# r of the steps with an FFN in high and low parts, epsilon on ScalarE, the denominators' product in halves, output sums in place, and a new order of several engines

**Profiler page.** How to read it: one execution, slowest core, us unless ns; L and a number is a source line. 1 busy time by engine, 2 the same in 40 slices (tenths; PEclk the granted TensorE clock), 3 DMA queues, 4 the chain that set the end, 5 groups by cost and what they waited for, 6 DMA issues and landing times.

```text
span 273.9 us, 7728 instructions
## 1 busy us (share of the span) xinstructions
PE 261.3 (95%) x3035; PEld 197.0 (72%) x3035; DVE 233.0 (85%) x561; ACT 164.9 (60%) x331; POOL 146.4 (53%) x167
## 2 busy tenths in 40 slices
PE   7999999999898999999999999999999999999894
PEld 7867657868675588758886688658875777685763
DVE  6759578979799989898999989997899877999494
ACT  2448696695746965486747965586438820354670
POOL 3545495579683678335833686355533624070542
PEclk9889999999999999999999999999999999999999
DMA  5910220000020022000400020001100020000213
GB/s 166 274 66 1 79 67 15 4 2 0 4 77 2 2 90 67 2 1 7 151 0 2 2 79 1 0 5 41 41 0 4 2 79 2 0 0 0 78 41 116
DMA packets 12180, 10.75 MB, mean 39 GB/s; under 512 B 2288, under 2 KB 12144, under 8 KB 12144
## 3 DMA queue, kind: packets, MB, share of 16 engines
q1 hardware_dynamic: 11392, 9.97, 11.5%
q10 hardware_dynamic: 752, 0.30, 0.4%
HBM read 6.07 MB, written 4.19 MB: 37 GB/s over the span
## 4 chain that ended last, share of the span: by engine, by line
PE 62%; DVE 20%; ACT 10%; issue 5%; POOL 2%; DVEq 0%; POOLq 0%; ACTq 0%
PE ps_x L514 7%; PE ps_x L529 7%; PE ps_x L536 6%; PE ps_x L418 5%; PE ps_z L485 5%; PE ps_y L501 4%; PE ps_y L506 4%; PE ps_x L567 4%; DVE xk L1184 4%; PE ps_z L589 3%; DVE stats L1053 3%; DVE qf L1089 2%; PE ps_x L522 2%; ACT eq L844 2%; PE ps_x L571 2%
## 5 line engine op out<-in xcount | busy, mean ns | idle before, releaser
L1125 DVE TENSOR_TENSOR probs<-ps_z,causal 128x1024 f32<-128x1024 f32 x32 | 38.7, 1210 | 2.5 <-PE ps_z L485 2.2
L276 POOL TENSOR_TENSOR xb_tok<-x_in,beta_bc 128x1024 f32<-128x1024 f32 x8 | 19.5, 2443 | 20.7 <-DVE x_tok L1169 20.7
L514 PE MATMUL ps_x<-wo_sb,oT 128*128 128x256 f32 x128 | 30.0, 382 | 0.0
L299 POOL TENSOR_TENSOR out_tok<-tanh_r,x_tok 128x512 f32<-128x512 f32 x14 | 18.3, 1315 | 20.1 <-DVE tanh_r L1197 19.8
L284 POOL TENSOR_TENSOR prod<-qf,ksum 128x1024 f32<-128x1024 f32 x7 | 16.5, 2363 | 23.4 <-DVE ksum L1098 23.4
L269 POOL TENSOR_TENSOR abo_tok<-a_tok,bo_bc 128x1024 f32<-128x1024 f32 x8 | 19.1, 2382 | 15.0 <-DVE prod L1118 6.0
L514 PEld LDWEIGHTS ps_x<-wo_sb,oT 128*128 128x128 f32 x128 | 23.4, 190 | 3.6 <-issue 0.5
L485 PE MATMUL ps_z<-qf,kfT 32*128 32x128 f32 x512 | 23.3, 296 | 1.9 <-ACT rden_bc L824 1.1
L229 POOL TENSOR_TENSOR rstd<-rstd,neg_half 128x4 f32<-128x4 f32 x23 | 23.9, 1038 | 1.8
L485 PEld LDWEIGHTS ps_z<-qf,kfT 32*128 32x128 f32 x512 | 17.2, 185 | 7.5 <-issue 3.2
L501 PE MATMUL ps_y<-qf,state 32*32 32x128 f32 x512 | 20.5, 274 | 1.0 <-DVE oT L1137 0.4
(11 more groups left out here) (184 smaller groups left out, 668.1 us busy)
## 6 DMA issues: line engine op xcount, KB each, us to landing
x_in<-in_L_attn_x_dram SPq DMA_DIRECT2D x8, 512.0 KB, 4.2
out_dram<-out_tok SPq DMA_DIRECT2D x16, 256.0 KB, 2.1
xr<-in_L_attn_Wq_dram ACTq DMA_DIRECT2D x1, 256.0 KB, 4.2
xk<-in_L_ffn_W_r_dram SPq DMA_DIRECT2D x1, 256.0 KB, 5.1
xk<-in_L_ffn_W_k_dram SPq DMA_DIRECT2D x1, 256.0 KB, 5.3
xr<-in_L_ffn_W_v_dram SPq DMA_DIRECT2D x1, 256.0 KB, 5.6
wo_sb<-in_L_attn_Wo_dram SPq DMA_DIRECT2D x4, 64.0 KB, 4.9
bo_bc<-in_L_attn_bo_dram SPq DMA_DIRECT2D x1, 128.0 KB, 5.3
```

Of the source, the lines that this page charges most:

```text
L276: PL.tensor_tensor(xb_tok[n % 2][:], x_in[n % XBUF][:], beta_bc[:].unsqueeze(1).to_broadcast([P, NB, D]), ALU.add).then_inc(s_xb, 1)
L299: PL.tensor_tensor(out_tok[:, 2 * i:2 * i + 2, :], tanh_r[:, i].rearrange("p (b d) -> p b d", b=2), x2_tok[m % 3][:, 2 * i:2 * i + 2, :], ...
L514: last = mm(bk_[:, (b % 2) * D:(b % 2 + 1) * D], oT[m % 2][:, a, b, :], wo_sb[:, a, :], start=(a == 0), stop=(a == 1))
L1125: V.tensor_tensor(probs[b % 2][:].rearrange("p g (r s) -> p g r s", s=HALF), ps_z[:, :, 0:2 * P].rearrange("p g (r s) -> p g r s", s=HALF) ...
```

**Timings so far.**

- median of 3 runs: 274.37 us (274.16 to 275.07)
- profiled execution, its time and its span: 275.64 us, span 273.9 us
- TensorE matmul, share of the span busy: 95%
- VectorE: 85%
- ScalarE: 60%
- GpSimd: 53%
- mean granted TensorE clock: 0.994
- chain that ended last: PE 62%, DVE 20%, ACT 10%, issue 5%, POOL 2%

**Task.**

```python
def feat(x): return elu(x) + 1
a = layernorm(x)
q, k, v = a @ Wq + bq, (a @ Wk + bk) @ Wc @ We, (a @ Wv + bv) @ Wc @ We   # 16, 4 and 4 heads of 16
qf, kf = feat(q), feat(k)
num = einsum('bhsf,bhsfd->bhsd', qf, cumsum(kf x v, axis=s))
den = einsum('bhsf,bhsf->bhs', qf, cumsum(kf, axis=s)) + 1e-6
y = a + (num / den) @ Wo + bo
x2 = x + layernorm(y) * gamma + beta
z = layernorm(x2); zp = z shifted by one token
xr, xk = mu_r * z + (1 - mu_r) * zp, mu_k * z + (1 - mu_k) * zp
out = x2 + sigmoid(xr @ W_r.T) * (square(relu(xk @ W_k.T)) @ W_v.T)
```

**Patch.**

- r of the full steps becomes three products of parts (`mix_r_parts`, `high_xr`, `low_xr`), with tiles of their own for xr's parts; v of chunk 6 in the finale too, and the queries of chunk 1.
- The exponential of the keys is taken of min(k, 0), by a ReLU and an Exp on ScalarE; VectorE's min goes. The epsilon of the denominators is added on ScalarE in the full steps, on VectorE before.
- GpSimd forms the product of qf and ksum in two halves, `prod` shares its tile with `eq`, and TensorE waits for each half.
- The output sum is written over `x2_tok` and stored from there; `out_tok` goes.
- Orders: the rounding of wq, the normalisation of chunk 1 (now on ScalarE) and the keys of step 0 come at other places; beta is added one step earlier for chunk 2; the finale takes the last residual, its norm and z in halves and transposes z of the last chunk ahead of v's product of chunk 6.

The diff, cut to its core:

```diff
--- before.py
+++ after.py
@@ -90,7 +90,7 @@
         ksum = pair("ksum", NB, P)
-        prod = sb("prod", 2, T)
+        prod = eq
         rden, rden_bc = sb("rden", P), pair("rden_bc", NB, 2, P)
@@ -104,7 +104,8 @@
         wr_p = [ctx.enter_context(nc.sbuf_tensor(f"wr_{part}", [P, KD, D], F32R)) for part in ("high", "low")]
-        xr_p, wr_split, s_xrh, s_xrl = aT_p, sem("wr_split"), sem("xr_high"), sem("xr_low")
+        xr_p = [ctx.enter_context(nc.sbuf_tensor(f"xr_{part}", [P, KD, T], F32R)) for part in ("high", "low")]
+        wr_split, s_xrh, s_xrl = sem("wr_split"), sem("xr_high"), sem("xr_low")
         s_aTh, s_aTl, wq_split = sem("aT_high"), sem("aT_low"), sem("wq_split")
@@ -188,8 +190,10 @@
                         sp.wait_ge(s_lastp, i + 1)
+                    if m >= 1:
+                        sp.wait_ge(out_stored[i], 16 * m)
                     sp.dma_start(chunk_at(out, m)[:, 2 * i:2 * i + 2, :],
-                                 out_tok[:, 2 * i:2 * i + 2, :]).then_inc(out_stored[i], 16)
+                                 x2_tok[m % 3][:, 2 * i:2 * i + 2, :]).then_inc(out_stored[i], 16)
 
@@ -281,8 +285,8 @@
                     pool.wait_ge(s_den_ps, n)
-                PL.tensor_tensor(prod[:], qf[n % 2][:], flat(ksum[n % 2]).unsqueeze(1).to_broadcast([P, 2, T]),
-                                 ALU.mult).then_inc(s_prod, 1)
+                for a in range(2):
+                    PL.tensor_tensor(prod[:, a, :], qf[n % 2][:, a, :], flat(ksum[n % 2]), ALU.mult).then_inc(s_prod, 1)
 
@@ -294,9 +298,7 @@
                     pool.wait_ge(s_gt, 2 * m + i + 1)
-                    if m >= 1:
-                        pool.wait_ge(out_stored[i], 16 * m)
-                    PL.tensor_tensor(out_tok[:, 2 * i:2 * i + 2, :], tanh_r[:, i].rearrange("p (b d) -> p b d", b=2),
+                    PL.tensor_tensor(x2_tok[m % 3][:, 2 * i:2 * i + 2, :], tanh_r[:, i].rearrange("p (b d) -> p b d", b=2),
                                      x2_tok[m % 3][:, 2 * i:2 * i + 2, :], ALU.add).then_inc(s_out, 1)
@@ -305,8 +307,6 @@
                     norm_x(n + 1)
-                if f == 0:
-                    add_beta(n - 1)
                 if f >= 0:
@@ -322,14 +322,13 @@
                         add_beta(n)
-                        pool.wait_ge(wq_split, 1)
-                        PL.tensor_tensor(wq_p[1][:], wq_sb[:], wq_p[0][:].bitcast(F32), ALU.subtract).then_inc(wq_split, 1)
                         pool.wait_ge(wr_split, 1)
...
                         add_bo(n)
+                        add_beta(n)
                     else:
@@ -343,13 +342,23 @@
                 token_difference(m)
-                second_norm(c)
+                for h in range(2):
+                    rows = slice(2 * h, 2 * h + 2)
+                    pool.wait_ge(s_st2, 8 * c + 4 * h + 4)
+                    if h == 0:
+                        pool.wait_ge(s_z, 4 * c)
+                    PL.tensor_tensor(neg_mean2[:, rows], mv2[:, rows, 0], neg_one[:, rows], ALU.mult).then_inc(s_nb2, 1)
+                    PL.tensor_tensor(rstd2[:, rows], mv2[:, rows, 1], ln_eps[:, rows], ALU.add).then_inc(s_rs2, 1)
+                    pool.wait_ge(s_rs2, 2 * c + 2 * h + 1)
+                    PL.tensor_tensor(rstd2[:, rows], rstd2[:, rows], neg_half[:, rows], ALU.pow).then_inc(s_rs2, 1)
+                    pool.wait_ge(s_rs2, 2 * c + 2 * h + 2)
+                    pool.wait_ge(s_nb2, 2 * c + 2 * h + 1)
+                    PL.tensor_tensor(nbias2[:, rows], neg_mean2[:, rows], rstd2[:, rows], ALU.mult).then_inc(s_nb2, 1)
                 finish(f)
...
                     pool.wait_ge(s_gl, 2 * i + 1)
-                    pool.wait_ge(out_stored[i], 16 * c)
-                    PL.tensor_tensor(out_tok[:, 2 * i, :], tanh_r[:, i, 0:D], x2_tok[c % 3][:, 2 * i, :],
+                    PL.tensor_tensor(x2_tok[c % 3][:, 2 * i, :], tanh_r[:, i, 0:D], x2_tok[c % 3][:, 2 * i, :],
                                      ALU.add).then_inc(s_lastp, 1)
@@ -389,6 +398,8 @@
             pool.wait_ge(pool_const, 3)
+            pool.wait_ge(wq_split, 1)
+            PL.tensor_tensor(wq_p[1][:], wq_sb[:], wq_p[0][:].bitcast(F32), ALU.subtract).then_inc(wq_split, 1)
             pool.wait_ge(rows_in, ROWS_IN)
@@ -453,8 +464,8 @@
             def denominators(n):
-                pe.wait_ge(s_prod, n + 1)
                 for a in range(2):
+                    pe.wait_ge(s_prod, 2 * n + a + 1)
                     for b in range(NB):
@@ -537,15 +548,15 @@
 
-            def mix_r_parts(i, bk_):
-                pe.wait_ge(s_xrh, 2)
+            def mix_r_parts(m, i, bk_):
+                pe.wait_ge(s_xrh, xr_value(m))
                 for b in (2 * i, 2 * i + 1):
...
                     if b == 0:
-                        pe.wait_ge(s_xrl, 2)
+                        pe.wait_ge(s_xrl, xr_value(m))
                     for k in range(KD):
@@ -637,10 +648,10 @@
                 transpose_z(0, x0, x2)
+                pe.wait_ge(s_pr, 8 * c + 2)
+                spread_reciprocals(c, (z0, z1, z2, z3))
                 pe.wait_ge(s_y, 2 * m + 1)
                 out_projection(m, 1, x1)
-                pe.wait_ge(s_pr, 8 * c + 2)
-                spread_reciprocals(c, (z0, z1, z2, z3))
                 scores(c, 1)
@@ -648,27 +659,22 @@
                     pe.wait_ge(s_y, 2 * m + (1 if f else 2))
-                    mix_r(f, 0, x1)
+                    pe.wait_ge(wr_split, 2)
+                    mix_r_parts(f, 0, x1)
                     pe.wait_ge(s_y, 2 * m + 2)
-                    mix_r(f, 1, x2)
+                    mix_r_parts(f, 1, x2)
                 outputs(c, 0)
...
                 pe.wait_ge(s_kv, 2 * n + 2)
-                if m >= 0:
-                    pe.wait_ge(wq_split, 2)
-                    query_parts(n, 0, x0)
-                else:
-                    queries(n, 0, x0)
+                pe.wait_ge(wq_split, 2)
+                query_parts(n, 0, x0)
                 if f >= 0:
...
                     pe.wait_ge(ffn_w_sb, 1)
-                if m >= 0:
-                    query_parts(n, 1, x1)
-                else:
-                    queries(n, 1, x1)
+                query_parts(n, 1, x1)
                 outputs(c, 1)
@@ -747,20 +753,20 @@
                 pe.wait_ge(s_zT, 2 * m + 2)
+                transpose_z(c, x0, x2)
                 pe.wait_ge(s_gt, 2 * f + 1)
-                mix_v(m, 0, x1)
-                transpose_z(c, x0, x2)
+                mix_v_parts(m, 0, x1)
                 pe.wait_ge(s_gt, 2 * f + 2)
-                mix_v(m, 1, ps_y)
+                mix_v_parts(m, 1, ps_y)
                 pe.wait_ge(s_rl, 2 * m + 1)
...
                 pe.wait_ge(wr_split, 2)
-                mix_r_parts(0, z2)
+                mix_r_parts(c, 0, z2)
                 pe.wait_ge(s_th, 2 * m + 2)
-                mix_r_parts(1, z3)
+                mix_r_parts(c, 1, z3)
                 pe.wait_ge(s_gt, 2 * m + 1)
@@ -833,7 +839,9 @@
                     act.wait_ge(s_kf, 2 * n)
-                AC.activation(ek[:], kb[:], ACT.Exp).then_inc(s_ek, 1)
+                AC.activation(ek[:], kb[:], ACT.Relu, scale=-1.0).then_inc(s_nk, 1)
+                act.wait_ge(s_nk, n + 1)
+                AC.activation(ek[:], ek[:], ACT.Exp, scale=-1.0).then_inc(s_ek, 1)
                 act.wait_ge(s_kv, 2 * n + 2)
@@ -859,6 +868,11 @@
 
+            def guarded_denominators(n):
+                act.wait_ge(s_den_ps, n + 1)
+                act.wait_ge(s_rb_ps, n)
+                copy(rden[:], x0[:, 0:P], bias=DEN_EPS).then_inc(s_den, 1)
+
             def state_blocks(n):
@@ -923,6 +939,13 @@
                     copy(ka_p[0][:, n, :], k_act[:, n, :]).then_inc(s_kah, 1)
+
+            def high_xr(m):
+                if m >= 1:
+                    act.wait_ge(s_r_ps, 2 * m)
+                for k in range(KD):
+                    act.wait_ge(s_xr, 2 * m + k + 1)
+                    copy(xr_p[0][:, k, :], xr[:, k].rearrange("p b t -> p (b t)")).then_inc(s_xrh, 1)
 
@@ -944,22 +967,27 @@
                     copy(flat(wrT), x1[:, :]).then_inc(ffn_w_sb, 1)
-                if c >= 1:
-                    for k in range(KD):
-                        act.wait_ge(s_aT, 2 * n + k + 1)
-                        copy(aT_p[0][:, k, :], aT[:, k, :]).then_inc(s_aTh, 1)
-                if c <= 2:
+                if c in (0, 2):
                     reciprocals(c)
+                if f >= 0:
+                    high_xr(f)
+                for k in range(KD):
+                    act.wait_ge(s_aT, 2 * n + k + 1)
+                    copy(aT_p[0][:, k, :], aT[:, k, :]).then_inc(s_aTh, 1)
+                if c == 1:
+                    reciprocals(c)
+                if c == 0:
+                    keys(n)
                 if n + 1 < NC:
                     normalise_x(n + 1)
-                keys(n)
+                if c >= 1:
+                    keys(n)
                 if f >= 0:
...
                 if c == 0:
```

(135 more changed lines are left out.)

**After the run.** About level: a run takes 0.25% less time than it did.

The kernel takes 273.88 us (273.78 to 274.53, 20 runs) against 274.54 (273.93 to 275.51, 20 runs of the kernel before in the same comparison): a ratio of 0.9975, 95% interval 0.9964 to 0.9985. That is 0.66 us faster. The forecast was 270.7 us, 3.7 us faster than the 274.37 it started from. The profiled execution took 273.80 us, with a span of 272.1.

A forecast was written before the change was run, and what follows sets the result against it. The prediction took TensorE and VectorE to bind the full steps in turn. It summed 274.4 + 0.5 (five steps) - 2.0 (start) - 0.5 (beta) - 1.7 (finale) = 270.7 us, range 266.8 to 274.6.

The forecast's parts named there:

- its two ends: First step and finale, where the forecast placed what is gained: about 2 us and 1.7 us.
- TensorE's 0.6 us a step: Full steps: r as 24 short products takes 2.88 us instead of 3.46, a saving expected to be waited away again.
- Its 0.25: Full steps: VectorE has 0.88 us more and a pause of 0.63 to absorb it, so its leg grows about 0.25.
- the pause of 0.63 us: Full steps: VectorE's one pause between a step's first mask and third divide, for eq, taken to absorb added work.
- 0.5 for an earlier addition of beta: Second and third steps: they lose an addition of beta ahead of the first norm, saving 0.5 us.
- the last full step to keep 0.6 us: Last full step: with no statistics of x to take, it alone should keep TensorE's 0.6 us saving.
- ScalarE has room for its additions: ScalarE's added work was expected to fit; the forecast's sum has no term for it.
- The start: First step: keys no longer behind x's normalisation, query features not behind wq's rounding, kfT ahead of states: about 2 us saved.
- The finale: End of kernel: last chunk's z made in halves and transposed ahead of v's product of 1.73 us, saving 1.7 us.

**Why the prediction was wrong.**

The main cause of the measured outcome: r of the full steps in high and low parts costs 1.75 us instead of saving anything. With r put back to f32 and all else of the change kept, the kernel took 272.13 us against 273.88. The parts do save TensorE's time: with the products in parts but the low part of xr not subtracted on VectorE, it took 269.66, so the 24 short products are worth 2.5 us, 0.6 in each full step but the first. The two subtractions on VectorE cost 4.2. They push what follows them back by 1.19 us, while VectorE paused only 0.43 us for the queries without them, so a full step takes 30.28 us with them and 29.52 without; the first full step takes 28.19 instead of 26.94. The rest of the change gains about 2.4 us: the ReLU on ScalarE in place of VectorE's min 1.28 (with the min put back alone the kernel took 275.16), the new start 0.87 (old start put back alone, 274.75), the new finale nothing (old finale put back alone, 273.70), other parts about 0.4. After the parts' cost 0.66 is left.

The forecast of 3.7 us failed at its two ends, the start and the finale. Point by point:

- The forecast said that VectorE would be co-bound in the full steps, that the new subtraction would eat TensorE's 0.6 us a step, and that the step would grow by about 0.25. This held in kind: the steps went from 30.26 to 30.29 us. Its 0.25 was 0.2 too much, as it added up lengths and not starts. It priced the subtraction at its 1.28 us, though the operation behind it starts only 1.15 us later for it. It took the pause of 0.63 us as all the room, though the query features could move up by 0.72 (they start 1.85 us behind the masked probabilities before the change and 1.13 after it). 1.15 less 0.4 for the min less 0.72 leaves 0.03: from the second gating product to the first query features it is 17.69 us before and 17.72 after. The Trainium skill, "Perfetto Trace Analysis", section "Optimization Strategy", speaks of kernels with several regimes whose most-contended engine changes over time. The trace agrees on a smaller scale: TensorE and VectorE change places inside one step of 30.3 us.
- In the first full step it missed a term. There VectorE waited for nothing between the mixes of r and the query features, and the subtraction came in with all its 1.28 us (28.19 us against 26.91 with r in f32). The rest of the change hid this: with r in f32 this step fell from 28.80 to 26.91 us, by 1.9, where the forecast had 0.5 for an earlier addition of beta in the second and third steps together. Which part gave the 1.9 was not run, but for the min, about 0.4.
- It expected the last full step to keep 0.6 us, since it takes no statistics of x. From the state update of the step before to its own it took 30.25 us before and 30.28 after. VectorE stood 1.42 us for GpSimd's token difference there in both kernels, behind two output sums, so the missing statistics gave it no room for more work.
- It said that ScalarE has room for its additions and put nothing for them. In the full steps that held. At the start it did not: with one Exp on ScalarE and the min back on VectorE, the state update of the second step came at 57.61 us, and at 58.47 with the second activation.
- The start was forecast at 2.0 us; the old start put back alone took 274.75, so it is worth 0.87. The step that failed: that moving the keys ahead of the normalisation of x takes that normalisation off the path. The change also put VectorE's sum of the values behind a mask, and ScalarE waited 1.04 us for it with the normalisation and the query features behind. With that one order undone the kernel took 273.18, 0.70 less. The other 0.4 of the miss stays open.
- The finale was forecast at 1.7 us; the old finale put back alone took 273.70, so it is worth nothing or minus 0.2. The step that failed: that z's transposes had waited behind v's product of 1.73 us. The product ended at 256.36 us, but the last part of z was complete only at 256.83, so the transposes as a whole could hardly have ended earlier; the product stood in the chain and held almost nothing up. Halving the norm did not make z earlier, since GpSimd's four small operations took 1.7 us in one piece and 4.1 in two halves; the power among them takes 0.70 us for two columns and 1.01 for four. And from the end of z to the first ReLU of the last chunk's k the new finale took 6.11 us and the old one 5.62: the differences and mixes for k are taken in turns there, each mix waiting for its difference, and the mixes for r start 3.02 us behind the first difference instead of 2.54. That is read from the timelines and was not run by itself. The Trainium skill, "GPSIMD Engine Reference", section 3.1, puts a dispatch with two software hops on each instruction; the 0.70 against 1.01 agrees with a large share that does not shrink with the columns.
- The range, 266.8 to 274.6, held the time, and the direction was right, but 3.7 us were forecast and 0.66 came. The two misses at the ends, 1.1 and 1.9 us, make the difference nearly by themselves. That the middle came out at the forecast's sum of nothing (0.5 lost in the full steps, 0.5 won by the addition of beta) is luck: it is made of 1.75 lost by r's parts, 1.28 won by the ReLU and some 0.4 won by parts that were not run.

What stays open: the four parts that were run alone (r's parts +1.75, finale +0.2, start -0.87, the keys' ReLU -1.28) add to -0.2; the other 0.4 us lie with what was not run alone, the orders of steps 1 and 2, epsilon on ScalarE, the product in halves and the output sums in place. Effects in one pipeline need not add.

**What to carry to other kernels.**

Splitting an f32 product moves work from TensorE to the engine that forms the parts. Count the pause of that engine in each stage before it, and count it as it will be once TensorE is faster: here a full step had 1.03 us of pause with the f32 products and 0.43 with the short ones, for a subtraction of 1.19, and the first full step had none behind it, while the whole kernel showed VectorE only 85% busy.

A product that stands in the chain ahead of another one is on the path only if the other's input was ready when it began; look at when the input ended: here 256.83 us for the input and 256.36 for the product. Halving a stage pays only if each engine of it takes about half the time for half the work.

When an operation is moved ahead on an engine with a fixed order, look at what the next operations on that engine wait for: the wait may simply move one place on.

**What the runs showed of the hardware.**

The granted TensorE clock fell to 0.53 to 0.61 of full speed between 12 and 16 us in one execution of the kernel before, in the midst of small products that followed one another without a gap; eight f32 products of 128 columns took 2.95 us instead of 1.86. The kernel after, and the kernel with the old start put back, showed 1.00 there in their profiled executions, so the order of the products alone does not bring it. Over whole executions, the mean granted clock was 0.994 in six of the 53 with the old start besides that one (275.59 to 276.08 us), and in none of 61 with the new start. A profiled execution that is 1.1 us above the median should be searched for such a stretch before its span is compared.

GpSimd's power on 128x2 values took 0.70 us and on 128x4 values 1.01.

On VectorE an operation can start before the one ahead of it is over by its listed length: a masking of 1.20 us had the next operation start 1.13 us behind its own start, and two subtractions listed with 1.27 us had it start after 1.19. Stretches are better added up from start to start.
